# GpSimd's steps of the second layer on one chunk at a time instead of a pair

**Trace summary.** One profiled execution on the slowest core, in us unless ns is written; L12 is line 12 of the kernel. 1 busy time (PEld: TensorE's weight loads), 2 busy tenths in 40 slices (PEclk: granted clock), 3 DMA queues, 4 the chain that ended last, 5 costly groups with the idle time before them and its releaser, 6 DMA issues.

```text
span 542.2 us, 5860 instructions
## 1 busy us (share of the span) xinstructions
PE 434.0 (80%) x2195; PEld 206.7 (38%) x2195; DVE 376.7 (69%) x572; ACT 274.5 (51%) x317; POOL 161.3 (30%) x106
## 2 busy tenths in 40 slices
PE   0387889999999998657889888884176399999997
PEld 0221222233333334413456655653165212221597
DVE  5868886431101016567999999998889998678575
ACT  2376675603333112357777876735777194555310
POOL 7450555500000002126898888850000000000000
PEclk9995999999999999755899999998556689999999
DMA  8994000000000000000000000000000000000001
GB/s 290 409 422 169 2 0 1 0 1 0 1 0 1 0 1 0 0 1 1 1 0 1 1 0 2 0 1 0 1 1 0 0 0 1 2 0 2 0 1 40
DMA packets 7482, 18.35 MB, mean 34 GB/s; under 512 B 5280, under 2 KB 5408, under 8 KB 5408
## 3 DMA queue, kind: packets, MB, share of 16 engines
q1 hardware_dynamic: 6480, 17.83, 8.4%
q10 hardware_dynamic: 976, 0.17, 0.2%
HBM read 17.47 MB, written 0.52 MB: 33 GB/s over the span
## 4 chain that ended last, share of the span: by engine, by line
PE 51%; DVE 38%; issue 4%; POOL 3%; ACT 3%; DMA 1%; ACTq 0%; DVEq 0%; POOLq 0%
PE ps L609 21%; DVE big L1276 7%; PE ps L698 4%; PE ps L831 4%; PE ps L709 4%; DVE big L1112 3%; DVE rowmax L1003 3%; PE ps L888 3%; DVE ps L1306 3%; PE ps L579 2%; PE ps L835 2%; DVE big L1139 2%; PE ps L822 2%; DVE big L1126 2%; DVE big L1120 2%
## 5 line engine op out<-in xcount | busy, mean ns | idle before, releaser
L609 PE MATMUL ps<-big,ht 128*64 128x512 f32 x384 | 84.3, 594 | 0.0
L698 PE MATMUL ps<-big 128*128 128x512 f32 (+3 forms) x92 | 45.0, 598 | 20.4 <-DVE big L1126 20.3
L709 PE MATMUL ps<-big,feat 128*66 128x128 f32 (+3 forms) x368 | 58.2, 314 | 0.0
L251 POOL TENSOR_TENSOR big<-big 128x1024 f32<-128x1024 f32 x16 | 43.6, 2728 | 34.7 <-ACT big L374 34.6
L1022 DVE TENSOR_TENSOR ht<-ps,st 128x512 f32<-128x512 f32 x6 | 4.2, 692 | 69.6 <-PE ps L622 69.6
L466 ACT ACTIVATE big<-ps,st 128x1024 f32<-128x1024 f32 x32 | 35.6, 1114 | 29.2 <-PE ps L822 29.2
L709 PEld LDWEIGHTS ps<-big,feat 128*66 128x66 f32 x368 | 43.4, 138 | 18.0 <-issue 14.4
L535 PE MATMUL ps<-idf,feat 128*64 128x128 f32 (+1 forms) x64 | 12.4, 352 | 45.2 <-DVE feat L970 21.7
L1306 DVE SCALAR_TENSOR_TENSOR ps<-big,st 128x1024 f32<-128x1024 f32 x32 | 41.3, 1292 | 7.8 <-ACT big L466 7.0
L609 PEld LDWEIGHTS ps<-big,ht 128*64 128x64 f32 x384 | 26.9, 137 | 51.3 <-issue 51.3
L1003 DVE TENSOR_REDUCE rowmax<-ps 128x1 f32<-128x1024 f32 x32 | 38.1, 1221 | 10.1 <-PE ps L569 9.8
(11 more groups left out here) (237 smaller groups left out, 795.8 us busy)
## 6 DMA issues: line engine op xcount, KB each, us to landing
big<-in_adj_t SPq DMA_DIRECT2D x16, 1024.0 KB, 21.7
xs<-in_x SPq DMA_DIRECT2D x1, 512.0 KB, 4.5
out<-xs SPq DMA_DIRECT2D x4, 128.0 KB, 2.0
idf<-in_ident ACTq DMA_DIRECT2D x1, 64.0 KB, 3.0
w_sb<-in_w ACTq DMA_DIRECT2D x1, 32.0 KB, 11.1
bias_sb<-in_bias ACTq DMA_DIRECT2D x1, 32.0 KB, 13.5
sel_sb<-in_sel ACTq DMA_DIRECT2D x1, 2.0 KB, 4.1
wkq<-in_w_k ACTq DMA_DIRECT2D x1, 2.0 KB, 3.7
```

Of the source, the lines that this page charges most:

```text
L251: nc.gpsimd.tensor_tensor(two("dist", b), two("dist", b), two("inv_s", b), ALU.mult)\
L609: last = nc.tensor.matmul(ps[h * D:(h + 1) * D, 6 + n % 2, :], src, attn[:, j, c * CH:(c + 1) * CH], start=(j == 0), stop=(j == T - 1))
L698: last = nc.tensor.matmul(ps[:, c % 2, s * P:(s + k) * P], xa[:, j * P:(j + 1) * P], xt[:, i * P:(i + k) * P], start=True, stop=True)
L709: return nc.tensor.matmul(ps[0:AUG, bank, (i % TC) * P:(i % TC + k) * P], src, w, start=first, stop=True, skip_group_check=True)
```

**Starting point.**

- median of 3 runs: 547.2 us (543.66 to 547.55)
- profiled execution: own time / span: 543.98 us / 542.2 us
- busy: PE, DVE, ACT, POOL: 434.0, 376.7, 274.5, 161.3 us
- instructions on POOL: 106

**Reference program.**

```python
def _logmap(y, x):
    u = _mobius_add(-x, y)
    un = jnp.clip(jnp.linalg.norm(u, axis=-1, keepdims=True), EPS, 1.0 - 1e-05)
    return 2.0 / _lambda_x(x) * jnp.arctanh(un) * (u / un)

def _L1_gnn_ref(x, adj):
    mask = adj > 0
    logs = jax.vmap(lambda xi: _logmap(x, xi))(x)
    v = jnp.sum(jnp.where(mask[..., None], logs, 0.0), axis=1)
    return _expmap(v, x)

x = x + _L0_gnn_ref(h, adj, L0_gnn_w_k, L0_gnn_w_q)
h = jnp.maximum(_layernorm(x, axis=-1), 0.0)
x = x + _L1_gnn_ref(h, adj)
```

**Modification.** Each of the three steps of GpSimd on a pair is issued as two instructions of 512 columns, one for each chunk. The semaphore of `un` and `atn` is raised by the second of the two alone; `w_up` raises its semaphore with each run, and the count that TensorE and VectorE wait for is adapted. The runs of single chunks number 41 instead of 27.

```diff
                 b = p - 1
                 if b < NB - 1:
                     pool.wait_ge(S["invs_ready"], b + 1)
-                    nc.gpsimd.tensor_tensor(two("dist", b), two("dist", b), two("inv_s", b), ALU.mult)\
-                        .then_inc(S["un_ready"], 1)
+                    for c in (2 * b, 2 * b + 1):
+                        last = nc.gpsimd.tensor_tensor(one("dist", c), one("dist", c), one("inv_s", c), ALU.mult)
+                    last.then_inc(S["un_ready"], 1)
                 b = p - LOG_LAG
                 if 0 <= b < NB and not on_vector(b):
                     pool.wait_ge(S["ln_ready"], b + 1)
-                    nc.gpsimd.tensor_tensor(two("atn", b), two("atn", b), two("dist", b), ALU.subtract)\
-                        .then_inc(S["atn_ready"], 1)
+                    for c in (2 * b, 2 * b + 1):
+                        last = nc.gpsimd.tensor_tensor(one("atn", c), one("atn", c), one("dist", c), ALU.subtract)
+                    last.then_inc(S["atn_ready"], 1)
                 b = p - W_LAG
                 if 0 <= b < NB - 1:
                     pool.wait_ge(S["w_ready"], b + 1)
                     if b >= R["w_up"] // 2:
                         pool.wait_ge(S["sum1_done"], 2 * b + 2 - R["w_up"])
-                    for s, n, j, i in runs(BATCHES[b], True):
-                        nc.gpsimd.tensor_tensor(two("w_up", b)[:, s * P:(s + n) * P], two("w", b)[:, s * P:(s + n) * P],
-                                                mask8[:, j, i * P:(i + n) * P], ALU.mult).then_inc(S["wup_ready"], 1)
+                    for c in (2 * b, 2 * b + 1):
+                        for s, n, j, i in runs(CHUNKS[c], True):
+                            nc.gpsimd.tensor_tensor(one("w_up", c)[:, s * P:(s + n) * P],
+                                                    one("w", c)[:, s * P:(s + n) * P],
+                                                    mask8[:, j, i * P:(i + n) * P], ALU.mult)\
+                                .then_inc(S["wup_ready"], 1)
...
-            wup_count.append(wup_count[-1] + len(runs(BATCHES[b], True)))
+            wup_count.append(wup_count[-1] + sum(len(runs(CHUNKS[c], True)) for c in (2 * b, 2 * b + 1)))
```

**Estimate beforehand.** The prediction took the use shared by GpSimd and VectorE, 14.7 of 15 us for two pairs, to bound the second layer. It summed 547.2 + 4 (split cost) - 1 (earlier entry) to about 550 us, range 543 to 557.

**Effect.** The edit cost 0.54% of the run time.

The changed kernel takes 548.73 us (median of 22 runs, 545.7 to 551.08), the kernel before 545.99 us (22 runs, 543.49 to 548.79). The ratio is 1.0054, 95% interval 1.0036 to 1.0071: slower by 0.54%, about 2.9 us.

A forecast was written before the change was run, and what follows sets the result against it.

The forecast's parts named there:

- within 1%: Whole kernel: the case that its time changes by at most 1%; chance 0.50, against 0.17 faster and 0.33 slower.
- The reading that the two engines exclude each other for whole instructions: Second layer: GpSimd and VectorE exclude each other when VectorE multiplies or subtracts two SBUF operands; 1.23 us then takes 2.84.
- A split costs 0.15 us: GpSimd's steps: each of 38 added instructions costs about 0.15 us where nobody interferes, 5.7 us in all.
- This shared use bounds the stage: Second layer, two pairs of chunks: GpSimd's 11.1 us and VectorE's 3.6 us exclude each other, filling 14.7 of 15 us.
- closely followed by VectorE: Second layer: VectorE itself, busy all the time, was taken as the next bound close behind the shared use.
- Two thirds of the 5.7 us reach the end: GpSimd's split steps: of 5.7 us added, some two thirds, 3 to 4 us, lengthen the kernel.
- The earlier entry gives back 1 us: VectorE's product enters after 1 us instead of 2, perhaps 0.5 us off every second one; 1 us gain in all.
- The way to the other side: Second layer: VectorE sets the pace and saves some 0.8 us in each of 7 double pairs: 541.5 us; over 1% faster had 0.17.

**Why the prediction was right in its number and wrong in one step.**

Forecast were 550 us, 3 us over 547.2 us, with "within 1%" the likeliest; measured were 548.73 against 545.99 us, slower by 0.54% (0.36 to 0.71%). The main cause: VectorE's operations with two operands in SBUF and GpSimd's steps exclude each other, and with 38 more instructions VectorE lost 3.7 us in two places of the second layer and won 1.3 us in all the others. In the two a mask held up its difference of the logarithms by 0.87 and 0.61 us, so that GpSimd's next norm went ahead of VectorE's product of the weights and held that up too. With these two operations of VectorE replaced by copies that read a single SBUF operand (the subtraction and the product left out), the kernel took 541.8 us with whole steps and 541.17 us with halves: the split then costs nothing.

- The reading that the two engines exclude each other for whole instructions was right. (It took its 1.15 us for the difference and 2.84 us for a held product from pieces of a chain; as whole instructions they are 1.21 and 2.92 us, which changes no step.) Taking the sharing away gave 4.3 us (ratio 0.9921, interval 0.989 to 0.9952), and took VectorE's product from 1638 to 1216 ns on average.
- A split costs 0.15 us: right. The norm went from 2.36 to 2.51 us, the mask from 2.01 to 2.15 us, and 38 of them made 5.5 us of GpSimd's time where nothing interferes.
- "This shared use bounds the stage", at 14.7 of 15 us, "closely followed by VectorE", was the step that failed. Were it so, each two pairs would have grown by some 0.7 us. They did not: without sharing two pairs take 14.0 to 14.7 us, and four of six in the kernel before 14.2 to 14.6. The change left four of six at 14.3 to 15.0 us, three of them shorter than before by 0.2 to 0.4 us, and put 1.8 and 1.9 us on two. In the first of these VectorE waited 0.87 us for a half mask and 0.96 us for a half norm and was then idle for 0.76 us; against that, 0.76 us of wait in its next product was gone. Only with the steps in four pieces (115 instructions more) did the shared use fill the time: GpSimd never rested, and two pairs took 16.0 to 16.3 us.
- "Two thirds of the 5.7 us reach the end" therefore has no ground, and that its sum came out is luck. The loss does not follow the number of instructions: the norm alone in halves (16 more) cost 1.3 us of the layer, the mask alone by chunks (14 more) 3.2 us, and all three steps (38 more) 2.4 us.
- "The earlier entry gives back 1 us" was right in direction, but left out what follows from it. Halves shortened two of VectorE's held products from 2.92 and 2.57 to 2.10 and 2.11 us; VectorE then came 0.57 us sooner to the mask of the next odd pair, which itself ended 0.55 us later, and met it. With the mask alone by chunks this was plainer: there the mask ended 0.2 us sooner and VectorE came 1.09 us sooner, and two pairs took 17.69 instead of 14.44 us. With 38 one-column instructions more, but whole steps, the kernel took 553.9 us, 1.3% over before: the layer grew by 7.2 instead of 2.4 us. There VectorE waited 2.2 us for a whole norm, in the changed kernel 0.96 us for half of it. The comparison isn't clean, as the extra instructions stand ahead of the steps and not inside them, so the 4.8 us are no measure of the give-back alone.
- The way to the other side was that VectorE sets the pace and is saved its whole excess (0.8 us in each two pairs, 7 times, which from 547.2 us gives 541.6). It was half true: VectorE's waits do reach the end, but the split did not lower them in all. The excess of its two operations over the 31.6 us that they take without sharing went from 9.4 to 10.6 us (sums of 27.9 and 13.1, then of 29.0 and 13.2 us).

What stays open: the places of the jumps are read from one trace of each kernel, that of the kernel before being among its fastest runs, and whether each execution has the same jumps is not shown. The order of the two engines turned with a few hundredths of a microsecond between them (0.04 us with the mask alone by chunks, 0.02 us with the tiny instructions). In the traces it turned wherever the difference was held up by 0.61 us or more and, leaving the kernel with four pieces aside, nowhere at 0.57 us or less, but no run turned one such order by itself. How much the run-out adds, from the last odd pair that GpSimd's norm still follows to the end of the layer (30.3 us before, 29.8 after, 27.4 to 27.5 without sharing) was not taken apart either.

**What to carry to other kernels.**

Where a trace shows the same VectorE operation at two durations, ask which GpSimd instruction was running when it started; the excess is a wait, though it counts as busy, and only what the pacing engine waits is paid. Here the price of one more instruction on the other engine wasn't its 0.15 us but the change of order that came with it, and each turned order cost two pairs 1.8 to 3.8 us. Time saved ahead of such a meeting can cause it as well as time lost, so compare where both engines stand, not one of them. The way out to look for is an operation of the pacing engine that reads one operand from SBUF: that was worth 4.3 us here, in a kernel that leaves the subtraction and the product out, so it is a bound and not a finished change. None of the splits made the kernel faster.

**What the runs showed of the hardware.**

- A VectorE reduction over an axis of length one (128x1024, one SBUF operand) takes 1.21 us, about as long as the undisturbed product of two operands (1.22 us), and GpSimd's norm beside it took 2.37 us on average instead of 2.73 us.
- GpSimd's multiplication takes 2.36 us on 1024 columns with both operands in 4 bytes and 2.01 us with one in one byte; a one-column instruction takes 0.19 us and delays the next by 0.15 us. The Trainium skill, page "GPSIMD Engine Reference", section "3.1 Elementwise — side-by-side cycle accounting", gives about 2.6 cycles an element for two inputs; taking (2.36 - 0.15) us for 1024 elements gives 2.16 ns, an estimate of 2.6 cycles at the 1.2 GHz of that page, so the trace agrees.
- A waiting VectorE operation gets in between two GpSimd instructions that are issued back to back: a mask in four pieces that takes 2.44 us undisturbed took 3.43 us with one VectorE operation in it, and 4.42 us with two.

The last point as the trace of the kernel in quarters shows it, on GpSimd:

```profile
256.94 2.44 POOL L270 TENSOR_TENSOR big<-big,mask 128x256 f32<-128x256 f32 x4
...
267.34 3.43 POOL L270 TENSOR_TENSOR big<-big,mask 128x256 f32<-128x256 f32 x4
...
273.47 4.42 POOL L270 TENSOR_TENSOR big<-big,mask 128x256 f32<-128x256 f32 x4
```

and on VectorE, one operation in the second of these masks and two in the third:

```profile
267.42 1.65 DVE L1147 TENSOR_TENSOR big<-big 128x1024 f32<-128x1024 f32 x1 [0.67 <-POOL big L260]
...
274.12 1.68 DVE L1141 TENSOR_TENSOR big<-big 128x1024 f32<-128x1024 f32 x1
275.84 1.55 DVE L1147 TENSOR_TENSOR big<-big 128x1024 f32<-128x1024 f32 x1
```
